# Second layer of a graph network: the gathered tiles' products two steps before the end of a pair

### What does this kernel compute?

```python
h = jnp.maximum(_layernorm(x, axis=-1), 0.0)
x = x + _L1_gnn_ref(h, L1_gnn_eps, src, dst)

def _L1_gnn_ref(feat, eps, edge_src, edge_dst):
    neigh = jax.ops.segment_sum(feat[edge_src], edge_dst, num_segments=feat.shape[0])
    return (1.0 + eps) * feat + neigh
```

### Which lines change?

The step of a pair at which the window products stand is no longer the constant 2 (counted from 0), but the number of the pair's steps less three: 3 in a pair of six steps, 7 in one of ten. The transposition stays one step ahead of it, `turned_out` in the step of the windows, and VectorE's additions two steps behind it, the last step of the pair; its loads of the window bases move with them.

```diff
@@ -79,9 +79,6 @@
 ROUNDS = 3 * PRE
 KEYED = 4
 AHEAD = 2
-WINDOWS_AT = ONLINE // 2 - 1
-ADD_AT = WINDOWS_AT + 2
-TURN_AT = WINDOWS_AT - 1
 HALVES = [(0, GATHERED // 2), (GATHERED // 2, GATHERED)]
 
 
@@ -93,6 +90,10 @@
     if isinstance(i, int) and i < FIRST_PRE:
         return CTILES * i
     return ONLINE * i + FIRST_PRE * PRE
+
+
+def windows_at(i):
+    return len(online_tiles(i)) - 3
 
 
 def piece(i, k):
@@ -719,7 +720,7 @@
                 if old:
                     counted_out(i)
                 for k, t in enumerate(online_tiles(i)):
-                    if k == TURN_AT + 1 and old:
+                    if k == windows_at(i) and old:
                         turned_out(i, u)
                     act.wait_ge(s_counts_mm, online_before(i) + k + 1)
                     act.activation(
@@ -958,9 +959,9 @@
                     mm.then_inc(s_counts_mm, 1)
                     if k >= 1 and (not isinstance(i, int) or i >= 1):
                         counted_sums(i, u, k)
-                    if k == TURN_AT and (not isinstance(i, int) or i >= 2):
+                    if k == windows_at(i) - 1 and (not isinstance(i, int) or i >= 2):
                         turned(i)
-                    if k == WINDOWS_AT:
+                    if k == windows_at(i):
                         pe.wait_ge(s_z[1][u], 16 * GATHERED * (n + 1))
                         pe.wait_ge(s_onehot[1], len(HALVES) * (i + 1))
                         if not isinstance(i, int) or i >= 1:
@@ -1490,7 +1491,7 @@
                         one_hot(i, u, t)
                     if t == 0 and old:
                         place_counted(i, u)
-                    if t == WINDOWS_AT + 1:
+                    if t == windows_at(i) + 1:
                         with dve.If(flag):
                             if not isinstance(i, int) or i >= 3:
                                 dve.wait_ge(s_counted_acc, i - 2)
@@ -1498,7 +1499,7 @@
                                 dve.wait_ge(s_acc[1], i)
                             far_windows(1, i, 0, 2 * i)
                             far_windows(1, i, 1, 2 * i + 1)
-                    if t == ADD_AT:
+                    if t == windows_at(i) + 2:
                         if not isinstance(i, int) or i >= 3:
                             dve.wait_ge(s_counted_acc, i - 2)
                         if old:
@@ -1510,9 +1511,9 @@
 
                     if t == 0:
                         flag = dve.value_load(table[0:1, i, ANY_COL:ANY_COL + 1], min_val=0, max_val=1)
-                    if t == ADD_AT - 2:
+                    if t == windows_at(i):
                         gathered_base = base_of(i, 0)
-                    if t == ADD_AT - 1 and old:
+                    if t == windows_at(i) + 1 and old:
                         counted_base = base_of(i - 2, BASE_COL)
 
             dve.wait_ge(s_keys, 6)
```

### Where does the old version spend its time?

The page is one execution under the profiler, slowest core; times in us unless marked ns, Lnnn a source line. Parts: engine busy times, 40 slices in busy tenths (PEclk is TensorE's granted clock), DMA queues, the critical chain, the costliest instruction groups (busy, mean ns, idle before and its releaser), DMA issues.

```text
span 3062.5 us, 82152 instructions
## 1 busy us (share of the span) xinstructions
PE 2495.1 (81%) x21537; PEld 1895.1 (62%) x21538; DVE 2628.3 (86%) x5053; ACT 2472.0 (81%) x5725; POOL 2169.6 (71%) x2192
## 2 busy tenths in 40 slices
PE   4777777777777777777777777774999999999998
PEld 3555555555555555555555555553888888888887
DVE  7999999999999999999999999997666666666665
ACT  4688888888888888888888888884877777777774
POOL 7677777777777777777777777774666666666663
PEclk9999999999999999999999999996999999999999
DMA  3122232222222232222222222222444444444443
GB/s 106 56 75 92 90 92 74 92 90 84 83 91 92 74 92 90 82 85 91 90 76 92 90 77 89 90 87 62 143 146 145 158 144 144 158 144 146 158 143 109
DMA packets 199464, 315.53 MB, mean 103 GB/s; under 512 B 112415, under 2 KB 173088, under 8 KB 174496
## 3 DMA queue, kind: packets, MB, share of 16 engines
q1 hardware_dynamic: 130434, 274.78, 25.4%
q0 software_dynamic: 68992, 40.28, 7.2%
HBM read 192.45 MB, written 122.41 MB: 103 GB/s over the span
## 4 chain that ended last, share of the span: by engine, by line
PE 39%; POOL 20%; issue 15%; DVE 11%; ACT 6%; DMA 6%; DVEq 1%; ACTq 0%; POOLq 0%; SPq 0%
POOL z_split L502 19%; PE last_bank L922 15%; PE banks L955 10%; PE banks L865 7%; DMA z_split<-table,idx 5%; DVE space_edges L1225 4%; ACT space_keys L618 4%; DVE space_edges L1218 2%; ACT space_nodes L725 2%; PE banks L837 2%; PE win_bank L774 2%; PE banks L849 1%; DVE h_split L1321 1%; DVE space_edges L1210 1%; PE win_bank L940 1%
## 5 line engine op out<-in xcount | busy, mean ns | idle before, releaser
L502 POOL DMA_INDIRECT z_split<-table,idx x1568 | 1523.9, 972 | 514.7 <-issue 471.6
L865 PE MATMUL banks<-w_sb,space_edges 128*128 128x256 f32 x3136 | 772.2, 390 | 169.0 <-DVE space_edges L1225 163.9
L549 POOL DMA_INDIRECT z_split<-table,idx x588 | 602.4, 1024 | 298.8 <-issue 146.5
L865 PEld LDWEIGHTS banks<-w_sb,space_edges 128*128 128x128 f32 x3136 | 585.7, 193 | 323.3 <-ACT space_edges L595 110.3
L774 PE MATMUL win_bank<-onehot,space_keys 128*32 128x128 f32 x3136 | 381.4, 275 | 306.3 <-issue 293.7
L774 PEld LDWEIGHTS win_bank<-onehot,space_keys 128*32 128x32 f32 x3136 | 328.3, 110 | 384.7 <-issue 383.7
L603 ACT ACTIVATE space_edges<-neg_iota,neg_loc 128x128 f32<-128x128 f32 x1568 | 477.7, 395 | 0.6 <-DVE fallback_rows L1119 0.6
L1236 DVE TENSOR_REDUCE space_keys<-space_edges 128x256 f32<-128x2048 f32 x196 | 446.1, 2276 | 0.0
L725 ACT ACTIVATE space_edges<-banks 128x1188 bf16<-128x1188 f32 x298 | 340.9, 1163 | 119.9 <-PE banks L955 119.8
L630 ACT ACTIVATE space_nodes<-banks 128x396 bf16<-128x396 f32 x576 | 285.1, 495 | 176.5 <-PE banks L849 171.5
L618 ACT ACTIVATE space_keys<-z_split,sh 128x24 f32<-128x24 f32 x1568 | 342.8, 302 | 96.0 <-DMA z_split<-table,idx 94.4
(11 more groups left out here) (140 smaller groups left out, 3185.7 us busy)
## 6 DMA issues: line engine op xcount, KB each, us to landing
pre_table<-space_nodes SPq DMA_DIRECT2D x96, 1188.0 KB
space_edges<-pre_table SPq DMA_DIRECT2D x48, 1188.0 KB
space_nodes<-pre_table SPq DMA_DIRECT2D x48, 1188.0 KB
z_split<-table,idx POOLq DMA_INDIRECT x2156
space_keys<-in_edge_t SPq DMA_DIRECT2D x196, 128.0 KB
idx<-in_src SPq DMA_DIRECT2D x196, 4.0 KB
sh<-in_sh SPq DMA_DIRECT2D x196, 16.0 KB
table<-h_split SPq DMA_DIRECT2D x5, 384.0 KB, 2.3
```

Of the source, the lines that this page charges most:

```text
L502: pool.indirect_dma_start(out=z[j][:, t, :], out_offset=None, in_=table_dram, in_offset=bass.IndirectOffsetOnAxis(ap=idx[j][:, t:t + 1], a ...
L549: pool.indirect_dma_start(out=z_split[u][:, t, :], out_offset=None, in_=table_2, in_offset=bass.IndirectOffsetOnAxis(ap=idx[u][:, t:t + 1] ...
L865: mm = pe.matmul(w_ps[q][:, t, :], hid[q][:, t * P:(t + 1) * P], w2_sb[:, :], start=True, stop=True)
```

### How long did it take before?

| | before |
|---|---|
| median of 3 runs | 3064.09 us (3063.85 to 3064.63) |
| profiled execution | 3064.34 us, span 3062.5 us |
| TensorE busy | 2495.1 us, 81% |
| VectorE busy | 2628.3 us, 86% |
| ScalarE busy | 2472.0 us, 81% |
| GpSimd busy | 2169.6 us, 71% |
| `last_bank` products, line 922, on the chain that ended last | 15% |
| counting products, line 955, on that chain | 10% |

### What was expected?

The prediction took TensorE to set the second layer's pace, leaving its wait for pair 0's gathered rows to gain from. From 3064.1 us it took 5.2 and added 1.0 for the later pairs: 3060.0 us, range 3056.5 to 3064.0.

### Faster or slower?

About level: a run takes 0.2% less time than it did.

With the change the kernel takes 3058.56 us (median of 22 runs, 3055.61 to 3061.38), before 3064.43 us (22 runs, 3061.48 to 3067.86). The ratio is 0.998, 95% interval 0.9974 to 0.9986: faster by 5.9 us, between 4.3 and 8.0.

A forecast was written before the change was run, and what follows sets the result against it.

The forecast's parts named there:

- 5.2 at the start: Second layer's start: steps four to eight of pair 0 run inside TensorE's 9.11 us wait, saving 5.2 us.
- 1.0 in the loop: The 96 later pairs: the moved transposition removes a cover, charged at 0.01 us a pair, 1 us.
- the bound of 0.2%: Whole kernel: chance 0.77 of a change within 0.2%, 0.17 of faster by more, 0.06 of slower by more.
- In the loop TensorE is busy for all but about 5 us in 338: Second layer, 2162 to 2500 us: TensorE busy 332.81 of 338 us, so moving window products frees at most about 5.
- The five steps fit into the wait: Pair 0: steps four to eight need about 6 us and fit into TensorE's 9.11 us wait.
- The landing of the rows stays where it was: Pair 0: gathering does not depend on the steps, so the first gathered rows should still land at 2131.99 us.
- 0.7 us is kept back: Pair 0: part comes back through two last steps at low clock and gathers beside busy VectorE; 5.2 us is kept.
- Pair 1 doesn't wait for its own rows: Pair 1, second layer's start: it meets its rows later in its steps, so it has no wait.
- The moved transposition uncovers the first eviction of a pair and costs 1 us: The 96 later pairs: step three's product needs the first eviction, which comes just in time; 0.01 us a pair.
- The named way to the other side: The 96 later pairs: late eviction makes step three wait 0.12 us each, 11.5 us, giving 3070.4 us; slower-by-over-0.2% chance 0.06.

### Why was the prediction right in its size, and which steps missed?

The main cause is the wait of pair 0. Pair 0 is the second layer's first pair of edge groups, the unit of its loop. TensorE had to stand 9.11 us behind its third step until the first gathered rows came in by DMA. With the window products moved to the eighth of ten steps, five more counting steps run in this time and the wait is 4.10 us. With the later place in the two ten-step pairs alone the kernel took 3060.54 us against 3064.74 before (ratio 0.9985, 0.9976 to 0.9994); with it in the 96 six-step pairs alone it took 3063.76 us (ratio 0.9995, 0.9986 to 1.0004, which holds 1). "Start" is here the time from the second layer's first counting product to that of its third pair, pair 2, and "loop" the rest up to the sums behind the last pair.

The forecast was 3060.0 us, from a gain of 4.2 (5.2 at the start less 1.0 in the loop). The measured gain is 5.9 us, with an interval from 4.3 to 8.0. The ratio of 0.998 lies on the bound of 0.2%; the forecast had put most of its chances within that bound.

- **In the loop TensorE is busy for all but about 5 us in 338, so the gain has to come from elsewhere.** This held. The loop takes 880.3 us, before 881.2.
- **The five steps fit into the wait.** This held: they ended at about 2128.9 us, and the rows came at 2132.99.
- **The landing of the rows stays where it was; 0.7 us is kept back for gathers beside a busy VectorE and for the low clock, so the start saves 5.2 us.** This step failed: the landing did not stay, and the two took 1.74 us in the changed kernel's trace. The gain of 5.88 us (the five steps behind the windows before) lost 0.84 us because the rows landed 13.62 us after the layer's first product instead of 12.78: one of pair 0's gathers took 1.76 us instead of 0.94, while VectorE went on with the next steps' factors. The four kernels with a later place in pair 0 agree: their rows landed after 13.54 to 13.62 us, in the two others after 12.75 and 12.78. The gain lost another 0.90 us because the steps from the ninth of pair 0 to the end of pair 1, windows included, took longer (14.15 us from the windows' end to pair 2's first step, before 13.25 from the ninth step's start to it): the first four of these steps now fell into the time in which the granted clock was 0.50, and the forecast had put only two there. So 5.88 - 0.84 - 0.90 = 4.14 us is what the start saved, not 5.2. The clock's part is not firm: the same stretch took 13.71 us with the ten-step pairs alone moved. The start lasted 28.13 and 28.64 us in the two kernels with both ten-step pairs moved and 32.78 and 33.51 in the two with neither moved, so it saves 4.1 to 5.4 us by these four traces.
- **Pair 1 doesn't wait for its own rows.** This held, and only because its place moved too: with pair 0 alone moved, pair 1 stood for 1.20 us before its windows, and the start saved 3.01 us.
- **The moved transposition uncovers the first eviction of a pair and costs 1 us.** This term has the wrong sign. The loop took 880.32 and 880.62 us in the two kernels whose six-step pairs have the windows in the fourth step, and 881.24 to 881.85 us in the four with the third, so the later place takes about 1 us less. The eviction comes in time: TensorE's short waits in the loop sum to 13.6 us, before 14.1. The named way to the other side, 0.12 us in each of 96 pairs, didn't happen: the loop would have been near 893 us.

The two errors lie against each other: 1.1 us less at the start, some 2 us better in the loop. That the sum came so near is in part luck. The traces of before and after account for about 5 us of the 5.9 in these two stretches (4.14 and 0.92). The means over all kernels with the same place give an estimate of 4.8 for the start and 1.0 for the loop, near the whole gain. From the sums behind the last pair to the end the profiled executions took 29.3 us before and 29.9 after; the four other traces lie between, in no order by the place of the windows. Where the loop's 1 us comes from isn't settled: a round of two pairs, from window products to window products, took 18.36 us before and 18.33 on average after, 1.3 us less over 46 rounds, while the first round of the loop took 0.42 us more; rows to 0.01 us don't show the instruction.

### What carries over to other kernels?

In a software pipeline look at its first rounds separately: the order that costs nothing in the steady loop can put an engine in front of data that the prologue can't have ready, and 5 us less of one wait were worth more here than the later place in 96 pairs. Work that needs late data goes as late in the round as its readers allow, in the first two rounds above all. When waiting time is filled, ask what the neighbours do with it: the filling work can make the awaited data later, and it moves other work into the time of low clock behind the wait.

### What did the runs show of the hardware?

- A gather on GpSimd took longer beside VectorE's work. In the two kernels in which VectorE stood waiting during pair 0's fourth gather it took 0.94 and 0.95 us; in the four in which VectorE worked on it took 1.72 to 1.76 us. It needs neither TensorE nor ScalarE at work: with the windows of the ten-step pairs in the fifth step both stood during this gather, and it took 1.72 us. The third gather overlapped VectorE's work as well and took 0.96 us, so overlap alone isn't enough; which operation does it was not tried. The Trainium skill, "SBUF — State Buffer", section "SBUF: two separate sides", says that GpSimd and VectorE share a pair of ports as an exclusive lock, and that a VectorE operation in a two-port mode keeps GpSimd from writing a transfer's descriptors. The long gather would fit this; whether one of VectorE's operations beside it runs in such a mode, no run here shows, and the short third gather shows that not every meeting costs time.
- Filling a wait didn't keep TensorE's clock up. In the changed kernel TensorE worked on five more steps in pair 0, stood for 4.10 us (the granted clock was 0.98 from 2130 to 2132 us) and was at a granted clock of 0.50 from 2132 to 2138 us. In the kernel with the ten-step pairs alone, with a wait of 4.64 us, the clock came back earlier: the same six products, the second group behind the wait, took 1.72 us there and 2.20 here. After waits of 9.11 and 9.01 us, in the two kernels with neither ten-step pair moved, the start took 32.78 and 33.51 us. So what the same work costs here differed from execution to execution by 0.5 to 0.7 us.
